# Key projections of a decoder's last attention, moved into the routed feed-forward two steps ahead of it

### Which function is being tuned?

```
# block three, feed-forward: top-1 routing, 16 experts, 80 places each
logits = tokens @ gate_w.T
combine, sec_mask = _top1_router(logits, capacity)
dispatch = einsum('sec,sd->ecd', sec_mask, tokens)
h = gelu(einsum('ecd,edf->ecf', dispatch, w1))
out = einsum('sec,ecd->sd', combine, einsum('ecf,efd->ecd', h, w2))

# block four, attention: a gated scan along the tokens (not shown)
# block four, cross-attention: 16 heads of 64; q from x, k and v from the context
w_qk = einsum('HIO,HiO->HIi', w_q, w_k)
w_vo = einsum('HIO,HOi->HIi', w_v, w_o)
a = einsum('HIi,BTI,Bti->BHTt', w_qk, x_query, x_key) / sqrt(64)
a = softmax(where(mask, a, -1e30))
out = einsum('BHTt,BHtI->BTI', a, einsum('HIi,BtI->BHti', w_vo, x_value))
```

### What does the change do?

Sixteen of the 32 units, all those of keys, leave the last attention. They are made in `routed2` instead, by a new function `early_keys`: eight while the scatter is under way, ahead of the wait for the loaded places, and eight behind the last expert, while the gather is under way. They rotate through PSUM banks 0 to 2, and ScalarE copies each in two halves into places of SBUF that are free at that time. TensorE waits for all eight copies before it goes on, both times. The key weights are loaded earlier, by a transfer of their own (512 KB) into a buffer that is free by then; the first expert weights of the last feed-forward now wait until all keys are copied. In the last attention six units instead of ten run ahead of the first scores, two instead of six around the first values, and two instead of four in each of the first four turns of the loop. Two VectorE operations that prepare the attention's mask move from behind the gated scan to ahead of block two's feed-forward.

```diff
+KEYS = 2 * NT
+KEY_BANK = (0, 1, 2)
...
+        key_places = [(x[:, at:at + 256], x[:, at + 256:at + 512]) for x, start, n in
...
+        early_wk = place["rope_tmp"]
...
 # SyncE
+            sp.wait_ge(s["h_ready"], NT * LN["x2"] + 1)
+            sp.dma_start(early_wk, dram["attn3"][:, 1024:2048]).then_inc(s["attn3_loaded"], 16)
...
             sp.dma_start(pack["attn3"], dram["attn3"]).then_inc(s["attn3_loaded"], 16)
...
+            sp.wait_ge(s["x3_staged"], KEYS)
             for c in range(EARLY3):
...
# TensorE, attention64
-                    pair, u = n // 8, n % 8
+                    pair, u = (n // 8, n % 8) if rope else (n // 4, n % 4)
...
-                    tokens = (HT if u < 4 else (HT if rope else CT))[:, 256 * pair:256 * pair + 256]
+                    tokens = HT[:, 256 * pair:256 * pair + 256]
...
-                for n in range(10):
+                for n in range(10 if rope else 6):
                     unit(n)
                 pe.wait_ge(s["b_wv_staged"], A64[name] // NT + 1)
                 scores(0)
-                for n in range(10, 13):
+                for n in range(10, 13) if rope else range(6, 7):
                     unit(n)
                 values(0)
-                for n in range(13, 16):
+                for n in range(13, 16) if rope else range(7, 8):
                     unit(n)
                 for t in range(NT):
-                    more = range(16 + 4 * t, 20 + 4 * t) if t < 4 else ()
+                    more = () if t >= 4 else range(16 + 4 * t, 20 + 4 * t) if rope else range(8 + 2 * t, 10 + 2 * t)
                     if t + 1 < NT:
                         scores(t + 1)
                     for n in more[0:1]:
                         unit(n)
                     turn(t)
-                    for n in more[1:2]:
+                    for n in more[1:2] if rope else ():
                         unit(n)
                     context(t)
-                    for n in more[2:3]:
+                    for n in more[2:3] if rope else more[1:2]:
                         unit(n)
                     if t + 1 < NT:
                         values(t + 1)
...
# TensorE, routed2
                 gated_weights()
+                early_keys(range(KEYS // 2))
+                pe.wait_ge(s["x3_staged"], KEYS // 2)
                 pe.wait_ge(s["c_loaded"], 16)
...
+                early_keys(range(KEYS // 2, KEYS))
+                pe.wait_ge(s["x3_staged"], KEYS)
+
+            def early_keys(units):
+
+                pe.wait_ge(s["attn3_loaded"], 16)
+                for n in units:
+                    if n >= 3:
+                        pe.wait_ge(s["x3_staged"], n - 2)
+                    for c in range(2):
+                        f = 2 * (n % 4) + c
+                        mm = pe.matmul(PS[:, KEY_BANK[n % 3], 256 * c:256 * c + 256], early_wk[:, f * P:(f + 1) * P],
+                                       CT[:, 256 * (n // 4):256 * (n // 4) + 256], start=True, stop=True)
+                    mm.then_inc(s["b_unit_ready"], 1)
...
# ScalarE, routed2
                 gated_weights()
+                early_keys(range(KEYS // 2))
                 act.wait_ge(s["c_turned"], 1)
...
+                early_keys(range(KEYS // 2, KEYS))
+
+            def early_keys(units):
+                for n in units:
+                    act.wait_ge(s["b_unit_ready"], 4 * A64["x3"] + n + 1)
+                    for c in range(2):
+                        last = act.activation(key_places[n][c], PS[:, KEY_BANK[n % 3], 256 * c:256 * c + 256], ACT.Copy)
+                    last.then_inc(s["x3_staged"], 1)
...
# VectorE, the order of the stages
             dve.wait_ge(s["rest_loaded"], 16)
+            dve.tensor_copy(m3f[:].rearrange("p a t k -> p (a t k)"), mask3.rearrange("p t a k -> p (t a k)"))
+            dve.drain()
+            dve.tensor_scalar(mask16[:].rearrange("p t a k -> p (t a k)"), m3f[:].rearrange("p a t k -> p (a t k)"), -1.0, 1e30, ALU.add, ALU.mult)
...
             gated_scan()
-            dve.tensor_copy(m3f[:].rearrange("p a t k -> p (a t k)"), mask3.rearrange("p t a k -> p (t a k)"))
-            dve.drain()
-            dve.tensor_scalar(mask16[:].rearrange("p t a k -> p (t a k)"), m3f[:].rearrange("p a t k -> p (a t k)"), -1.0, 1e30, ALU.add, ALU.mult)
```

More of the change, by code:

```diff
@@ L218, in decoder_program @@
         wx = sb("wx", [P, RING, 3, P])
+        flat3 = lambda x: x[:].rearrange("p a b c -> p (a b c)")
+        key_places = [(x[:, at:at + 256], x[:, at + 256:at + 512]) for x, start, n in
+                      ((pos, 0, 4), (pos, 3328, 1), (qT, 0, 2), (flat3(rope_sum), 0, 2), (flat3(wx), 0, 3), (flat3(m3f), 0, 2),
+                       (mask0[:].rearrange("p t k -> p (t k)").bitcast(F32), 0, 1)) for at in range(start, start + 512 * n, 512)]
+        key_places.append((qS[:].rearrange("p a b -> p (a b)"), flat3(vsrc)))
+        early_wk = place["rope_tmp"]
         hid = kx[:, 0].rearrange("p i h n -> p i (h n)")
@@ L808, in unit @@
                     elif not rope and n >= 4:
-                        pe.wait_ge(s["x3_staged"], n - 3)
-                    tokens = (HT if u < 4 else (HT if rope else CT))[:, 256 * pair:256 * pair + 256]
+                        pe.wait_ge(s["x3_staged"], KEYS + n - 3)
+                    tokens = HT[:, 256 * pair:256 * pair + 256]
                     for i in range(2 if rope else 1):
@@ L828, in scores @@
                     pair = t // 2
-                    pe.wait_ge(s["b_staged" if rope else "x3_staged"], 8 * pair + 8)
+                    if rope:
+                        pe.wait_ge(s["b_staged"], 8 * pair + 8)
+                    else:
+                        pe.wait_ge(s["x3_staged"], KEYS + 4 * pair + 4)
                     if t:
@@ L841, in scores @@
                                 at = 128 * (t % 2) + 64 * a
-                                mm = pe.matmul(PS[x:x + 64, 4 + a, 64 * c:64 * c + 64], q64[f, c, at:at + 64], k64[f, c, at:at + 64],
+                                keys = k64[f, c, at:at + 64] if rope else key_places[4 * pair + c // 2][c % 2][f, at:at + 64]
+                                mm = pe.matmul(PS[x:x + 64, 4 + a, 64 * c:64 * c + 64], q64[f, c, at:at + 64], keys,
                                                start=False, stop=(c == 7))
@@ L1028, in gated_scan @@
                     pe.matmul(PS[:, c, :], states[:, P * c:P * c + P], wouts_wide, start=False, stop=True).then_inc(s["g_out"], 1)
-                pe.wait_ge(s["attn3_loaded"], 16)
+                pe.wait_ge(s["attn3_loaded"], 32)
                 value_weights("x3")
@@ L1311, in unit @@
                 def unit(n):
-                    pair, u = n // 8, n % 8
+                    pair, u = n // 4, n % 4
                     if pair >= 2:
                         act.wait_ge(s["b_scores"], base + 2 * pair - 2)
-                    act.wait_ge(s["b_unit_ready"], 4 * base + n + 1)
-                    act.activation(pairs64[pair % 2][u // 4][:, 512 * (u % 4):512 * (u % 4) + 512], PS[:, n % 4], ACT.Copy,
-                                   scale=0.125 if u < 4 else 1.0).then_inc(s["x3_staged"], 1)
+                    act.wait_ge(s["b_unit_ready"], 4 * base + KEYS + n + 1)
+                    act.activation(pairs64[pair % 2][0][:, 512 * u:512 * u + 512], PS[:, n % 4], ACT.Copy, scale=0.125).then_inc(s["x3_staged"], 1)
                 def exps(t):
@@ L1336, in attention64 @@
                 staged = name == "x3"
-                for n in range(12) if staged else ():
+                for n in range(7) if staged else ():
                     unit(n)
@@ L1340, in attention64 @@
                 values(0)
-                for n in range(12, 16) if staged else ():
+                for n in range(7, 8) if staged else ():
                     unit(n)
                 for t in range(NT):
-                    more = range(16 + 4 * t, 20 + 4 * t) if staged and t < 4 else ()
+                    more = range(8 + 2 * t, 10 + 2 * t) if staged and t < 4 else ()
                     for n in more[0:1]:
@@ L1347, in attention64 @@
                     turned(t)
+                    if t + 1 < NT:
+                        exps(t + 1)
+                    context(t)
                     for n in more[1:2]:
@@ L1350, in attention64 @@
                     if t + 1 < NT:
[L1351 to L1355, removed]
                         values(t + 1)
-                    for n in more[3:4]:
-                        unit(n)
             def experts(name):
```

### What did one profiled run look like?

How to read it: one execution, slowest core, us unless ns; L and a number is a source line. 1 busy time by engine, 2 the same in 40 slices (tenths; PEclk the granted TensorE clock), 3 DMA queues, 4 the chain that set the end, 5 groups by cost and what they waited for, 6 DMA issues and landing times.

```text
span 969.6 us, 20080 instructions
## 1 busy us (share of the span) xinstructions
PE 692.5 (71%) x7931; PEld 496.6 (51%) x7947; DVE 548.3 (57%) x1237; ACT 326.0 (34%) x617; POOL 285.5 (29%) x348
## 2 busy tenths in 40 slices
PE   2774689988979999677897676666285599983060
PEld 2653244455657886455565454455284377763040
DVE  6678777745457675487545674676301524445421
ACT  1111556632210324354423552553031155540010
POOL 3222011114446554201244454001302202230606
PEclk9988799999979999988998775688578689996575
DMA  9300000001100000000050000000142600006162
GB/s 344 120 1 2 7 8 6 4 1 33 33 17 1 2 2 2 2 2 1 19 196 1 1 1 1 1 1 1 47 138 79 225 1 3 2 2 216 42 175 65
DMA packets 30654, 43.72 MB, mean 45 GB/s; under 512 B 8832, under 2 KB 22272, under 8 KB 30064
## 3 DMA queue, kind: packets, MB, share of 16 engines
q1 hardware_dynamic: 23600, 36.10, 10.9%
q0 software_dynamic: 1808, 4.07, 1.4%
q10 hardware_dynamic: 5168, 2.46, 0.9%
HBM read 34.58 MB, written 7.60 MB: 44 GB/s over the span
## 4 chain that ended last, share of the span: by engine, by line
issue 42%; PE 26%; POOL 12%; DVE 8%; POOLq 6%; DMA 3%; ACT 2%; DVEq 1%; ACTq 0%
PE PS L815 9%; POOL ln_rstd L1473 3%; POOLq L1589 3%; POOL X L1588 3%; PE PS L823 3%; POOLq L1472 2%; PE PS L876 2%; PE PS L842 2%; PE PS L973 2%; PE PS L981 2%; PE PS L868 1%; POOL hatm L1598 1%; POOL slots L1593 1%; POOL mx L1506 1%; DVE arena L1661 1%
## 5 line engine op out<-in xcount | busy, mean ns | idle before, releaser
L1471 POOL TENSOR_TENSOR ln_var<-ln_mv,eps_col 128x1 f32<-128x1 f32 (+1 forms) x64 | 16.2, 254 | 240.0 <-DVE ln_mv L1668 224.2
L815 PE MATMUL PS<-HT,arena 128*128 128x256 f32 x320 | 80.9, 403 | 1.9 <-ACT HT L1128 1.0
L922 PE MATMUL PS<-HT,wx 128*128 128x512 f32 x160 | 75.3, 595 | 1.6 <-ACT HT L1126 1.6
L1588 POOL TENSOR_TENSOR X<-X,arena 128x512 f32<-128x512 f32 x40 | 50.6, 1267 | 75.1 <-DVE arena L1661 75.0
L815 PEld LDWEIGHTS PS<-HT,arena 128*128 128x128 f32 x320 | 62.5, 201 | 15.6 <-issue 2.9
L1661 DVE TENSOR_TENSOR arena<-arena,PS 128x512 f32<-128x512 f32 x40 | 27.5, 687 | 57.4 <-ACT arena L1364 57.4
L1661 DVE TENSOR_TENSOR hatm<-PS,pack_const 128x512 f32<-128x512 f32 x64 | 41.0, 684 | 30.0 <-PE PS L815 30.0
L930 PEld LDWEIGHTS PS<-wx,arena 128*128 128x128 f32 x320 | 41.4, 191 | 25.7 <-issue 15.3
L1567 POOL TENSOR_TENSOR probs<-probs,rden 128x512 f32<-128x512 f32 x32 | 32.7, 1042 | 73.9 <-DVE rden L2112 73.4
L384 PE MATMUL PS<-pack_const,H 128*128 128x128 f32 x88 | 18.6, 356 | 49.6 <-DVE H L1673 36.8
L1364 ACT ACTIVATE arena<-PS 128x512 f32<-128x512 f32 x40 | 23.9, 598 | 75.1 <-PE PS L922 75.1
(11 more groups left out here) (400 smaller groups left out, 1692.4 us busy)
## 6 DMA issues: line engine op xcount, KB each, us to landing
arena<-in_w SPq DMA_DIRECT2D x16, 512.0 KB, 5.1
arena<-in_w SPq DMA_DIRECT2D x8, 1024.0 KB, 11.3
wx<-in_moe SPq DMA_DIRECT2D x20, 192.0 KB, 2.4
arena<-in_attn SPq DMA_DIRECT2D x1, 3072.0 KB, 16.4
slots<-hat SPq DMA_DIRECT2D x1, 2048.0 KB, 8.7
arena<-in_attn SPq DMA_DIRECT2D x1, 2048.0 KB, 8.2
probs<-slots SPq DMA_DIRECT2D x8, 256.0 KB, 3.7
outs<-hatm ACTq DMA_DIRECT2D x8, 256.0 KB, 3.0
```

Source lines behind the costliest of these rows:

```text
L815: mm = pe.matmul(PS[:, (2 * (n % 2) + i) if rope else n % 4, 256 * c:256 * c + 256], weight[:, f * P:(f + 1) * P], tokens, start=True, sto ...
L922: mm = pe.matmul(bank(2 * h + i), wx[:, p, i], HT[:, 512 * h:512 * h + 512], start=True, stop=True)
L1588: pool.tensor_tensor(x, x, moe_t[:, h], ALU.add).then_inc(s["m_added"], 1)
```

### How long did it take before?

| | |
|---|---|
| time, median of 3 runs | 976.35 us (975.28 to 979.1) |
| the profiled execution | 971.41 us, span 969.6 us |
| TensorE matmul | 692.5 us busy, 71% |
| TensorE weight load | 496.6 us busy, 51% (overlaps the matmuls) |
| VectorE | 548.3 us busy, 57% |
| ScalarE | 326.0 us busy, 34% |
| GpSimd | 285.5 us busy, 29% |
| granted TensorE clock, mean | 0.851 of full speed |

### Faster or slower?

The edit saved 1.4% of the run time.

The changed kernel takes 965.05 us, median of 4 runs (962.48 to 966.7), against 977.51 us (975.28 to 979.1) for the kernel before: a ratio of 0.9862, with a 95% interval of 0.9824 to 0.99, or 12.5 us less. The profiled execution took 962.48 us.

The account below looks back on a forecast made before the run. The prediction took TensorE itself to be the chain in the last attention. Savings of 3.5 + 1 + 3.2 + 2, about 9.7 us, taken a little lower for the uncertain clock, gave 967.0 us, range 962.5 to 971.5.

Parts of the forecast that it names:

- Six units instead of ten ahead of the first scores: Last attention, before its first scores: four warm units go from ten that take 11.10 us; minus 3.5 us.
- Two instead of six around the first values: Last attention, around the first values: four units go, but the first tile's softmax soon ends the wait; minus 1 us.
- Two instead of four in each of four turns: Last attention's loop: about 1.9 us removed per turn, copies of 1.09 us exposed; net 0.8 a turn, minus 3.2 us.
- The scatter's eight units: Block three's routed feed-forward, during the scatter: transposes start 1.6 us late, warm experts give 4 us back; net minus 2 us.
- The gather's eight units: Block three's routed feed-forward, during the gather: some 8 us of units fit in 18.3 us of TensorE idleness; free.

### Why was the prediction right, and what its sum left out?

The prediction was 967.0 us, 9.4 less than the 976.35 measured ahead of it, in a range of 962.5 to 971.5; the measured time is 965.05 us, 12.5 less than the kernel before in the same comparison (ratio 0.9862, interval 0.9824 to 0.99). The main cause: sixteen key units, 64 matmul instructions (a unit projects 256 tokens into one PSUM bank, which ScalarE copies out), left the last attention, where the chain of waits is TensorE's almost throughout. They went to two stretches of the routed feed-forward in which TensorE waited for transfers: the scatter of the tokens to the experts' places and the gather of the results. Each kernel was traced twice. From its first unit to its last scores the attention went from 80.3 to 71.6 us in the traces. With these units taken out and made nowhere else, the kernel ran at 0.9879 of the time before (0.9849 to 0.991); with the early units added and the attention left as it was, at 1.0014 (0.9975 to 1.0053).

**Six units instead of ten ahead of the first scores, minus 3.5 us: right in size.** They took 11.10 us and take 7.41, 3.7 less. The low clock falls on the first ones either way: before, the granted clock was 0.50 from 778.8 to 782 us and 1.00 from 784.5 on, and in the changed kernel it is 0.50 from 782.6 to 785 us and 1.00 from 787 on. But not all of the 3.7 us is work that went. In the kernel without any key units and in the one that made all sixteen during the gather, the same six units took 8.45 and 8.43 us, with a granted clock of 0.64 over them against 0.73: some 1 us of the 3.7 came only with units in the scatter. The prediction did not have that part.

**Two instead of six around the first values, minus 1 us: right.** From the end of the first tile's scores to the start of the second's it was 7.2 us and is 5.8, 1.4 less; in between, the first softmax and ScalarE's copy of the values stand on the chain now.

**Two instead of four in each of four turns, minus 3.2 us: right, and for the reason given.** The prediction took the removed work, 1.9 us a turn, less the copies of the turned probabilities, which the moved unit used to cover. From the second scores to the sixth it was 43.9 us and is 40.3, 3.6 less, or 0.9 a turn. The two units that went had taken 0.87 and 0.86 us. Two copies show, not one: ScalarE also copies the unit's own result, 0.60 us, ahead of them. So from the end of a turn's first unit to its contexts it took 1.74 us before, for the transposes and the unit behind them, and takes 1.71 now: that unit gave nothing, and the gain is the other one's. With the unit put behind the transposes on both engines, ScalarE left the chain, a turn took 9.06 us instead of 10.03, and the attention another 3.9 us less.

**The scatter's eight units: 1.6 us late, 4 us back, net minus 2 us: right within what two traces show.** From the first scatter to the first transposes it was 17.0 us and is 17.7 in one trace, 19.1 in the other; from there to the last expert's store 35.9 us became 33.2 and 31.6. The net is 2.0 and 2.3 us less. When all sixteen units ran in the gather instead, the stretch from scatter to store took 52.8 us again, as before, against 50.9 and 50.6. What makes the experts faster is the clock: the granted clock over the first 10 us from those transposes on was 0.50 and is 0.83 or, in the second trace, 1.00, the two levels being 1.2 and 2.4 GHz; with all sixteen units in the gather it was 0.50, and with the early units added to an unchanged attention 1.00. In the kernel before, TensorE had been idle for 8.68 us ahead of these transposes; in the changed one it had been idle for 0.75 us, with 8.7 us of units ahead of that. The Trainium skill states, under "TensorE: Matmul & The Clock Gate", in "Part 1: The HAM clock gate", that "the default state is throttled, and activity releases the throttle"; these rows agree. In the time of the whole kernel these 2 us are not shown: with the early units added and the attention as before it took 975.67 us against 974.99, with room for a gain of up to 2.4 us in the interval.

**The gather's eight units, free: right.** They ran for 7.07 us, and 12.60 us of idle time remained behind them. From the last expert's store to the attention's first unit it took 38.8 us before, 38.4 and 38.2 after; with no key units at all it took 37.1 us, with all sixteen in this stretch 37.2.

**What the sum left out: the stretches that the change does not touch.** The sum holds nothing for them. Behind the last scores, the changed kernel took 106.2 and 106.4 us in its two traces, the kernel before 110.5 and 110.3. The clearest part of it is the attention's last output and the router behind it, in the timelines of TensorE; first before, then after:

```profile
871.98 3.68 PE L876 MATMUL PS<-arena 128*128 128x128 f32 x16 [1.21 <-ACT arena L1333]
879.12 3.53 PE L1035 MATMUL PS<-pack_rest,HT 128*128 128x128 f32 x16 [0.78 <-ACT HT L1126]
```

```profile
867.15 2.05 PE L892 MATMUL PS<-arena 128*128 128x128 f32 x16 [1.21 <-ACT arena L1364]
872.67 2.02 PE L1067 MATMUL PS<-pack_rest,HT 128*128 128x128 f32 x16 [0.78 <-ACT HT L1158]
```

The same matmuls, after the same waits (the last column), ran mostly at the low clock before (granted 0.54 and 0.55) and at the full clock after (1.00): 3.1 us. The first of the two took 3.7 us in all three traces of kernels with the key units in the attention and 2.05 in all five of those without, so that these 1.6 us went with the shorter attention each time.

Ahead of the scatter it went the other way, by 6.2 us in one trace and 2.9 in the other. Half of the 6.2 us had arisen by 151 us, long before the first operation that the change moves or adds, the mask's, at 462.5 us of that trace. These windows end at the same layer norm, first before, then after (stretch, length, busy by engine with instructions, granted clock, share of the transfer engines, GB/s):

```profile
118.61:147.88 29.27, 26.52 (x387) 13.96 (x393) 22.90 (x51) 17.08 (x29) 2.64 (x7) 1.00 0.04 7
```

```profile
118.61:150.98 32.37, 29.27 (x387) 14.23 (x393) 23.42 (x51) 17.08 (x29) 3.01 (x7) 0.89 0.04 6
```

The same 387 matmuls took 3.1 us longer at a lower granted clock. At the layer norm ahead of the mask's operations (457.9 us in the kernel before) the two traces of the changed kernel were 3.4 and 1.3 us late, and four more of kernels with a part of the change 1.1 to 6.5 us. By the next layer norm (522.1 us), behind block two's feed-forward, the first had lost another 2.8 us and each of the other five 1.6 to 1.7. The clock shows there too, before (granted 1.00) and after (0.58):

```profile
475.32 1.88 PE L922 MATMUL PS<-HT,wx 128*128 128x512 f32 x4
```

```profile
480.17 3.21 PE L938 MATMUL PS<-HT,wx 128*128 128x512 f32 x4
```

The mask's two operations, which the change moved ahead of this stage, are over before its first matmul, and nothing waits for them: in the changed kernel's second trace they end at 461.9 us, and that matmul starts at 462.4, behind ScalarE's copy. The earlier load of the key weights is issued only at 560.3 and 557.8 us of the two traces, behind all this.

Two of these points stay open. In all six traces of kernels with the change or a part of it the scatter came 2.7 to 8.5 us later than in the two traces of the kernel before, and in the five of them without key units in the attention the stretch behind the last scores was 1.8 to 4.4 us shorter. Whether the change shifts TensorE's clock in block two's feed-forward and behind the last scores, or these traces happen to fall so, was not settled: no kernel was run with the mask's move alone. That the two differences largely cancel was luck: the sum had neither.

The measured 12.5 us, with its interval of 9.8 to 17.2, agrees with the 11.0 and 11.5 us that the touched stages give in the two pairs of traces; the spans of these pairs differ by 9.2 and 12.5 us. The forecast of 9.4 us was somewhat low: the attention alone gave 8.7 us where its three terms add up to 7.7.

### What carries over to other kernels?

Where one engine's chain sets a stage and part of its work depends on nothing nearby, look for the stretches in which that engine waits for transfers, and read two things from the trace: the hole's length, and whether the work ends before the wait does. Count what remains turn by turn, since a removed unit may have covered another engine's copy: half the units gone gave 0.9 us a turn, and another 1.0 us came from putting one remaining unit where the copies are. Compare stages between traces, not whole spans, and take a second trace of both kernels, since the stretch up to the scatter, with none of the moved units in it, differed by 3 us between two traces of the same kernel.

### What did the runs show of the hardware that was not expected?

TensorE's clock rises and falls at other moments in different executions of the same program. The two traces of the changed kernel differ by 3.0 us up to the first scatter (693.3 and 690.3). The same 387 matmuls that took 32.37 us at a granted clock of 0.89 in its first trace took 29.28 us at 1.00 in its second:

```profile
118.66:147.94 29.28, 26.52 (x387) 13.96 (x393) 22.89 (x51) 17.68 (x31) 2.63 (x6) 1.00 0.04 7
```

Its eight scatter units took 8.67 us in the first trace and 10.01 in the second. The Trainium skill states under "TensorE: Matmul & The Clock Gate", in "Part 1: The HAM clock gate", that the gate's rhythm is free-running, so that "it doesn't reset when your kernel starts". The two traces of the changed kernel agree with this; the two of the kernel before, equal within 0.3 us up to the scatter, do not show it.
